# The 120 lowest columns summed by TensorE in frames of four tiles, and a shorter reach of the key comparison

### What does this kernel compute?

```
def _L0_gnn_ref(feat, edge_weight, src, dst):
    loop = jnp.arange(n, dtype=src.dtype)
    s = jnp.concatenate([src, loop]); d = jnp.concatenate([dst, loop])
    w = jnp.concatenate([edge_weight, jnp.ones((n,), feat.dtype)])
    deg_out = jax.ops.segment_sum(w, s, num_segments=n)
    deg_in = jax.ops.segment_sum(w, d, num_segments=n)
    inv_sqrt_out = jnp.where(deg_out > 0, jax.lax.rsqrt(deg_out), 0.0)
    inv_sqrt_in = jnp.where(deg_in > 0, jax.lax.rsqrt(deg_in), 0.0)
    wn = w * inv_sqrt_out[s] * inv_sqrt_in[d]
    def step(h, _):
        agg = jax.ops.segment_sum(h[s] * wn[:, None], d, num_segments=n)
        return ((1.0 - ALPHA) * agg + ALPHA * feat_0, None)
    h, _ = jax.lax.scan(step, feat, None, length=10)
    return h
...
x = _layernorm(x + _L0_gnn_ref(x, edge_weight, src, dst), axis=-1)
x = _layernorm(x + _L1_gnn_ref(x, edge_attr_64, edge_index, ...), axis=-1)
```

### What was edited?

- The lowest 120 columns (24 before) are made by TensorE, from tiles 0 to 159 (0 to 71 before), in batches 80 to 99 of 196 (the last 9 before); in the plan of batches over rounds each of these 20 counts as three. The indirect adds begin at tile 146 (66 before): 237 rounds, of which 36 are sums (257 and 56 before), and the chunk of 20 rounds that looked two tiles ahead and back is gone.
- Four tiles make a frame of 10 columns, counted from the column of the frame's first edge. TensorE sums a frame in two banks; VectorE reads the frame's place in a ring of 58 columns from a register, and adds the two banks there. The columns are stored in five pieces of 24 as they are finished.
- In the folded rounds each edge's key is compared with the 80 keys in front of it (before: with the 256 of its own tile and the one ahead, times a mask). ScalarE's queue loads these 80 keys for every edge, four DMAs for a load; one instruction compares up to 20 tiles, and one reduces them.
- Some checks of the input are added for this and some dropped (`count_reach`, `count_frames`, `count_near(2)`, the unmatched weights); `x` is loaded when the columns are stored, not after the last round.

```diff
--- before.py
+++ after.py
@@ -50,15 +50,24 @@
 AGG = 16 * P
 STREAMS = 4
 
-CHUNKS = [(20, 2), (36, 1), (36, 1), (36, 1), (36, 1), (33, 1), (15, 1), (14, 1), (13, 1), (7, 1), (7, 1), (4, 1)]
-SUM_CHUNKS = 2
-COLS = 24
-COL_TILES = 72
-COL_WIDE = 6
-FIRST_TILE = 66
+CHUNKS = [(36, 1), (36, 1), (36, 1), (36, 1), (33, 1), (15, 1), (14, 1), (13, 1), (7, 1), (7, 1), (4, 1)]
+SUM_CHUNKS = 1
+COLS = 120
+COL_TILES = 160
+COL_AT = 80
+COL_WEIGHT = 3
+FRAME = 4
+FRAME_COLS = 10
+SPAN_RUN = 8
+PIECE = 24
+FIRST_TILE = 146
 FETCH_AT = 12
 HOT_FROM = 15
-LOAD_ROUNDS = (5, 5, 3)
+LOAD_ROUNDS = (3, 3)
+FOLD_LOAD = 5
+REACH = 80
+REACH_FROM = 36864
+REACH_ROW = 808
 FIRST_LOADS = (1, 1, 2)
 TOP_PIECES = ((0, 416), (416, 704), (704, 1024))
...
@@ -1071,15 +1080,32 @@
...
+    COL_BATCHES = range(COL_AT, COL_AT + COL_TILES // HB)
+    HOT_WORK = [sum(COL_WEIGHT if z in COL_BATCHES else 1 for z in range(n + 1)) for n in range(HOT_BATCHES)]
+
     def hots_upto(rnd):
-        return max(0, rnd + 1 - HOT_FROM) * HOT_BATCHES // (ROUNDS - HOT_FROM)
+        part = max(0, rnd + 1 - HOT_FROM) * HOT_WORK[-1] // (ROUNDS - HOT_FROM)
+        return sum(1 for z in HOT_WORK if z <= part)
 
     def hot_tile(n, t):
-        return (COL_TILES + n * HB + t) % TILES
-
-    COL_FROM = HOT_BATCHES - COL_TILES // HB
...
+    STORE_AFTER = {COL_AT + (LAST_FRAME[j] + 1) * FRAME // HB: [] for j in range(PIECES)}
+    for j in range(PIECES):
+        STORE_AFTER[COL_AT + (LAST_FRAME[j] + 1) * FRAME // HB].append(j)
...
-        sp.wait_ge(rows_loaded[0], 16)
+        sp.dma_start(reach_i, bass.AP(dst.tensor, dst.offset + REACH_FROM - REACH, [[REACH_ROW, P], [1, REACH_ROW + REACH]])).then_inc(reach_loaded, 16)
+
+        sp.wait_ge(rows_loaded[0], LOADED[0])
...
-        sp.wait_ge(rows_done, ROUNDS)
+        sp.wait_ge(cols_stored, 16 * PIECES)
...
-        sp.wait_ge(cols_turned, 1)
-        sp.dma_start(dense_v[GROUP_ROW[0]:GROUP_ROW[0] + NT, 0:COLS].rearrange("(h p) c -> p h c", p=P), columns).then_inc(cols_stored, 16)
...
+            if c >= SUM_CHUNKS:
+                for s in range(STREAMS):
+                    at = (CHUNK_AT[c] + s * size + i) * P - REACH
+                    act.dma_start(fold_in[n % 2][:, s * m:(s + 1) * m, :], bass.AP(key_rows.tensor, key_rows.offset + at, [[1, P], [P, m], [1, REACH]])).then_inc(rows_loaded[n % 2], 16)
+                return
             at = (CHUNK_AT[c] + i - near) * P
-            for a, of in enumerate((key_rows,) if c >= SUM_CHUNKS else (key_rows, edge_weight)):
+            for a, of in enumerate((key_rows, edge_weight)):
                 rows = of[at:at + size * STREAMS * P].rearrange("(s e) -> s e", s=STREAMS)[:, 0:(m + 2 * near) * P]
                 act.dma_start(row_in[n % 2][a][:, :, 0:(m + 2 * near) * P], rows.partition_broadcast(P)).then_inc(rows_loaded[n % 2], 16)
...
+                for j in STORE_AFTER[n] if n in STORE_AFTER else []:
+                    act.wait_ge(cols_ready, j + 1)
+                    act.dma_start(dense_v[GROUP_ROW[0]:GROUP_ROW[0] + NT, j * PIECE:(j + 1) * PIECE].rearrange("(h p) c -> p h c", p=P),
+                                  columns[:, :, j % 2 * PIECE:(j % 2 + 1) * PIECE]).then_inc(cols_stored, 16)
...
 
+        def low_places():
+            first = dst_f[0:1, 0:COL_TILES].rearrange("p (f s) -> p f s", s=FRAME)[:, :, 0]
+            v.memset(columns, 0.0)
+            v.tensor_scalar(low_viol[:, 0], dst_f[:, 0:COL_TILES], float(COLS), None, ALU.is_lt)
+            v.tensor_scalar(low_off[0:1, :], first, float(RING), None, ALU.is_ge)
+            dve.wait_ge(turn_bases, 1)
+            link(v.tensor_scalar(low_base, banks[:, 6, 384:384 + FRAMES], float(COLS), None, ALU.min))
+            link(v.scalar_tensor_tensor(low_off[0:1, :], first, float(2 * RING), low_off[0:1, :], ALU.is_ge, ALU.add))
+            v.tensor_tensor(low_w, low_viol[:, 0], w_tab[:, 0:COL_TILES], ALU.mult)
+            v.tensor_tensor(low_rel.rearrange("p (f s) -> p f s", s=FRAME), dst_f[:, 0:COL_TILES].rearrange("p (f s) -> p f s", s=FRAME),
+                            low_base.unsqueeze(2).broadcast_to([P, FRAMES, FRAME]), ALU.subtract)
+            link(v.scalar_tensor_tensor(low_off[0:1, :], low_off[0:1, :], -float(RING), low_base[0:1, :], ALU.mult, ALU.add))
+            link(v.tensor_copy(low_at[0:1, :], low_off[0:1, :]))
...
+        def count_reach():
+            dve.wait_ge(reach_loaded, 16)
+            link(v.tensor_copy(reach_f, reach_i))
+            link(v.tensor_tensor(reach_at[:, 0:REACH_ROW], reach_f[:, REACH:REACH + REACH_ROW], reach_f[:, 0:REACH_ROW], ALU.is_equal))
+            link(v.tensor_reduce(bad[:, 7:8], reach_at[:, 0:REACH_ROW], AX, ALU.add))
...
             is_digit(hot_dst[:, n % 2], dst_lo, QUART).then_inc(hots_made, 1)
-            if n >= COL_FROM:
-                for t in range(HB):
-                    k = hot_tile(n, t)
-                    lo, hi = SPANS[k]
-                    m = hi - lo
-                    if k >= 2:
-                        dve.wait_ge(cols_used, k - 1)
-                    cut(v.scalar_tensor_tensor(col_mask[:, k % 2, 0:m], iota_ps[:, lo:hi], low_dst[:, k:k + 1], w_tab[:, k:k + 1].broadcast_to([P, m]), ALU.is_equal, ALU.mult, accum_out=matched[:, k:k + 1]))
-                    v.tensor_tensor(col_hot[:, k % 2, 0:m, :], hot_hi[:, n % 2, t, 0:NB].unsqueeze(1).broadcast_to([P, m, NB]), col_mask[:, k % 2, 0:m].unsqueeze(2).broadcast_to([P, m, NB]), ALU.mult).then_inc(cols_made, 1)
+            if n in COL_BATCHES:
+                for t in range(0, HB, FRAME):
+                    make_frame(n, t)
+            if n == COL_BATCHES[-1] + 1:
+                add_frame(FRAMES - 1)
+
+        def make_frame(n, t):
+            k = hot_tile(n, t)
+            f = k // FRAME
+            of_frame = slice(k, k + FRAME)
+            same, mask = col_same[:, f % 2], col_mask[:, f % 2]
+            cut(v.tensor_tensor(same, iota_ps[:, 0:FRAME_COLS].unsqueeze(1).broadcast_to([P, FRAME, FRAME_COLS]), low_rel[:, of_frame].unsqueeze(2).broadcast_to([P, FRAME, FRAME_COLS]), ALU.is_equal))
+            cut(v.tensor_tensor(mask, same, low_w[:, of_frame].unsqueeze(2).broadcast_to([P, FRAME, FRAME_COLS]), ALU.mult))
+            for s in range(FRAME):
+                lo, hi = span(k + s)
+                m = hi - lo
+                if k + s >= 2:
+                    dve.wait_ge(cols_used, k + s - 1)
+                v.tensor_tensor(col_hot[:, (k + s) % 2, 0:m, :], hot_hi[:, n % 2, t + s, 0:NB].unsqueeze(1).broadcast_to([P, m, NB]),
+                                mask[:, s, lo:hi].unsqueeze(2).broadcast_to([P, m, NB]), ALU.mult).then_inc(cols_made, 1)
+            if f:
+                add_frame(f - 1)
+
+        def add_frame(f):
+            if f in CLEAR_AT:
+                j = CLEAR_AT[f]
+                dve.wait_ge(cols_stored, 16 * (j + 1))
+                cut(v.memset(columns[:, :, j % 2 * PIECE:(j % 2 + 1) * PIECE], 0.0))
+            at = dve.value_load(low_at[0:1, f:f + 1], min_val=0, max_val=RING - 1)
+            dve.wait_ge(cols_used, (f + 1) * FRAME)
+            for b in range(2):
+                to = columns[:, :, 5 * b:5 * b + RING_ROW - 5][:, :, bass.ds(at, 5)]
+                cut(v.tensor_tensor(to, banks[:, 2 * (f % 2) + b, 0:5 * NB].rearrange("p (d h) -> p h d", h=NB), to, ALU.add))
+            dve.sem_inc(frames_added, 1)
+            for j in range(PIECES):
+                if LAST_FRAME[j] == f:
+                    if j and j % 2 == 0:
+                        cut(v.tensor_tensor(columns[:, :, 0:FRAME_COLS], columns[:, :, 0:FRAME_COLS], columns[:, :, RING:RING_ROW], ALU.add))
+                        cut(v.memset(columns[:, :, RING:RING_ROW], 0.0))
+                    dve.sem_inc(cols_ready, 1)
...
             size, near = CHUNKS[c]
             keys, weights = row_in[load % 2]
             if c >= SUM_CHUNKS:
-
-                e = slice(at * P, (at + 2) * P)
-                for s, t in enumerate(round_tiles(rnd)):
-                    last = v.scalar_tensor_tensor(junk[:, s, 0:2 * P], keys[:, s, e], key[:, t:t + 1], prior_ps, ALU.is_equal, ALU.mult, accum_out=same_before[:, t - SUM_TILES:t - SUM_TILES + 1])
-                last.then_inc(rows_done, 1)
-                dve.wait_ge(rows_done, rnd + 1)
-                m = LOADS[load][2]
-                if at == m - 1:
+                if at == 0:
+                    m = LOADS[load][2]
 
                     def of_load(z, first):
                         cols = z[:, CHUNK_AT[c] - first:CHUNK_AT[c] - first + size * STREAMS]
-                        return cols.rearrange("p (s i) -> p s i", s=STREAMS)[:, :, i + 1 - m:i + 1]
-                    v.tensor_scalar(fold_keep[:, :, 0:m], of_load(same_before, SUM_TILES), 0.0, -1.0, ALU.is_gt, ALU.add)
-                    fold(v.scalar_tensor_tensor(fold_else[:, :, 0:m], of_load(same_before, SUM_TILES), 0.0, of_load(trash, SUM_TILES), ALU.is_gt, ALU.mult))
```

(132 more changed lines are left out.)

75 lines of the change are left out of this document (38 added, 37 removed).

### Where does the old version spend its time?

One profiled execution on the slowest core, in us unless ns is written; L12 is line 12 of the kernel. 1 busy time (PEld: TensorE's weight loads), 2 busy tenths in 40 slices (PEclk: granted clock), 3 DMA queues, 4 the chain that ended last, 5 costly groups with the idle time before them and its releaser, 6 DMA issues.

```text
span 9451.7 us, 147025 instructions
## 1 busy us (share of the span) xinstructions
PE 7974.5 (84%) x50439; PEld 4253.4 (45%) x50439; DVE 4550.7 (48%) x13997; ACT 5553.7 (59%) x7291; POOL 6980.4 (74%) x7533
## 2 busy tenths in 40 slices
PE   3877728999999999999999999999999766666666
PEld 3776613333333333333333333333333456666665
DVE  8999823333333333333333333333333555566666
ACT  2444306888888888888788888888888311111111
POOL 6777766777777777777777777777777577777776
PEclk5555559999999999999999999999999677677776
DMA  9993428999999999999999999999999555555554
GB/s 360 362 346 127 158 34 289 358 341 349 347 339 345 333 352 347 338 344 336 342 346 333 349 335 350 345 338 345 335 346 341 146 146 144 146 145 144 146 143 122
DMA packets 1397635, 2644.38 MB, mean 280 GB/s; under 512 B 684234, under 2 KB 723181, under 8 KB 1396624
## 3 DMA queue, kind: packets, MB, share of 16 engines
q1 hardware_dynamic: 989328, 2214.41, 65.7%
q0 software_dynamic: 233888, 257.77, 10.5%
q10 hardware_dynamic: 173664, 162.70, 5.4%
HBM read 2401.68 MB, written 232.39 MB: 279 GB/s over the span
## 4 chain that ended last, share of the span: by engine, by line
POOL 49%; PE 21%; issue 17%; DVE 9%; DMA 4%; ACT 1%; SPq 0%; DVEq 0%; POOLq 0%; ACTq 0%
POOL arena L1791 32%; PE banks L2636 16%; POOL arena L1807 16%; DVE arena L2128 4%; DVE arena L2199 2%; POOL dense L1760 2%; PE banks L2594 2%; DMA arena<-node_rows,src_idx 2%; PE banks L2698 1%; ACT arena L1842 1%; DVE arena L2218 1%; DMA dense<-arena 1%; PE banks L2691 1%; DMA x_sb<-key_rows 0%; PE banks L2736 0%
## 5 line engine op out<-in xcount | busy, mean ns | idle before, releaser
L1862 ACT ACTIVATE arena<-arena 128x1024 f32<-128x1024 f32 x4900 | 4760.9, 1044 | 1302.1 <-DMA arena<-dense 1252.8
L1791 POOL DMA_INDIRECT arena<-node_rows,src_idx x4528 | 4273.4, 944 | 1401.5 <-issue 1369.6
L2636 PE MATMUL banks<-arena,u_sb 128*64 128x512 f32 x11760 | 2606.7, 594 | 199.5 <-ACT arena L1862 199.4
L2636 PE MATMUL banks<-arena 128*64 128x512 f32 x12000 | 2658.9, 593 | 0.0
L1807 POOL DMA_INDIRECT arena<-kv_rows,src_idx x1563 | 1482.4, 948 | 544.8 <-issue 476.0
L2636 PEld LDWEIGHTS banks<-arena,u_sb 128*64 128x64 f32 x11760 | 859.6, 137 | 1626.1 <-issue 1537.9
L2636 PEld LDWEIGHTS banks<-arena 128*64 128x64 f32 x12000 | 884.0, 137 | 1446.8 <-issue 1369.8
L1760 POOL DMA_INDIRECT dense<-arena x1028 | 1009.5, 982 | 397.5 <-issue 322.4
L2340 DVE TENSOR_SCALAR arena<-banks,step_rel,w_tab 128x64 f32<-128x64 f32 x4538 | 1214.4, 337 | 116.5 <-DVE arena L2351 87.8
L2412 DVE MEMSET arena<- 128x128 f32 x510 | 83.9, 165 | 2003.9 <-PE banks L2691 1999.9
L1944 ACT ACTIVATE banks<-arena 128x64 f32<-128x64 f32 x196 | 44.6, 228 | 1670.8 <-DVEq L2496 1663.8
(11 more groups left out here) (301 smaller groups left out, 5321.4 us busy)
## 6 DMA issues: line engine op xcount, KB each, us to landing
arena<-dense SPq DMA_DIRECT2D x3490, 512.0 KB
dense<-blank SPq DMA_DIRECT2D x8, 13056.0 KB, 109.6
arena<-in_dst_dram SPq DMA_DIRECT2D x195, 512.0 KB
arena<-node_rows,src_idx POOLq DMA_INDIRECT x4528
dense<-blank SPq DMA_DIRECT2D x1, 50000.0 KB, 218.2
arena<-in_edge_attr_dram SPq DMA_DIRECT2D x195, 256.0 KB
x_sb<-key_rows ACTq DMA_DIRECT2D x27, 1792.0 KB
u_sb<-key_rows ACTq DMA_DIRECT2D x22, 1792.0 KB
```

The costliest lines, as they stand in the source:

```text
L1791: gp.indirect_dma_start(out=rows_in[:, n % ROWS, s, :], out_offset=None, in_=rows, in_offset=bass.IndirectOffsetOnAxis(ap=idx.bitcast(U32) ...
L1862: nc.scalar.activation(planes[:, q % PLANES, half, :], ring[:, n % SLOTS, :], ACT.Relu, scale=-1.0 if half else 1.0).then_inc(planes_act, 1)
L2636: done = mm(banks[h * D:(h + 1) * D, sum_slot(k, g), :], u, rows[:, h * 512:(h + 1) * 512], start=first, stop=last, tile_position=(0, h * ...
```

### How fast was the old version?

| | before |
|---|---|
| median of 3 runs | 9453.57 us (9451.56 to 9457.66) |
| the profiled execution, its own time (span) | 9451.7 us |
| PE busy | 7974.5 us (84%) |
| DVE busy | 4550.7 us (48%) |
| ACT busy | 5553.7 us (59%) |
| POOL busy | 6980.4 us (74%) |
| first and last start of an indirect add of a tile (L1760) | 43.5 us, 1438.3 us |
| first dense row loaded by the steps, end of its wait in the chain | about 1461 us (1450.00 + 10.65) |

### What was predicted before the run?

GpSimd's row of indirect adds was taken to set the end of the setup, with about 8000 us behind it untouched. Savings of 102, about 15 and some 8 us made about 125 us: 9330 us, range 9295 to 9385 us.

### Did it help?

Slower: a run takes 1.4% more time than it did.

The changed kernel takes 9587.5 us (median of 4 runs, 9582.2 to 9589.0) where the kernel before, beside it, takes 9452.6 us: the ratio is 1.0144, 95% interval [1.0130, 1.0158]. I had forecast 9330 us.

What follows compares the result with a forecast made beforehand.

Steps and rivals of the forecast that it cites:

- 80 adds fewer: GpSimd's setup path: 20 rounds removed, 80 adds at about 1.27 us each, 102 us less.
- 15 us fewer waits for landings: GpSimd's adds: of 36.7 us waiting for earlier adds to land, about 15 us go, columns no longer stored among sum rounds.
- 8 us fewer for VectorE: GpSimd's adds: the 24.2 us of waits for VectorE shrink by some 8 us.
- priced the frames at 150 us of VectorE's time: VectorE's column work: the frames cost perhaps 150 us, with turns between VectorE and TensorE for each tile.
- the waits would stay hidden: 20 column batches: VectorE may run ahead of GpSimd in the folded rounds, so its waits there should stay hidden.
- The rival: Column batches, 160 passes, two buffers: over 2.5 us a tile, VectorE falls behind, sum rounds start late; 9490 us, slower 0.04.
- The other half of that rival: Matrix clears, sharing DMA engines with 2560 small packets for each load, would hold GpSimd too; same 9490 us, 0.04.
- Issue gaps: GpSimd's adds: each of about 1.27 us includes a gap of 0.32 us, gone with each of 80 adds.
- The comparison: VectorE's folded rounds: one comparison and one reduction of 1600 elements, about 1.9 us each, against 9.5 us for 20 tiles.
- some 120 us were foretold: VectorE's work: some 230 us less over 804 tiles, some 40 us from 80 unsummed tiles, frames costing perhaps 150 us.

### Why was the prediction wrong?

The prediction had GpSimd's indirect adds as what sets the end of the setup, and summed: 80 adds fewer at 1.27 us (102 us), 15 us fewer waits for landings and 8 us fewer for VectorE, so 125 us less and 9330 us. It held the waits of VectorE in the 20 column batches for hidden, as VectorE may run ahead of GpSimd, and priced the frames at 150 us of VectorE's time, with no price for the turns between the engines. Measured were 9587.5 us against 9452.6 us before, 135 us more.

**The step that failed is that the waits would stay hidden.** They did not, and this is the main cause of the loss. The column work costs 209 us: the changed kernel without its masks, frames and column products (its columns stay empty) takes 9378.4 us. Each of its 20 batches is a relay in which VectorE makes one-hots, ScalarE scales them, TensorE multiplies them by the plain products and then turns to the columns, and VectorE waits 6.6 us for that in the batch read from the trace, before the two frames go back and forth. A column batch takes 22.6 us; a plain one, without columns, 5.4 us in the mean. As VectorE also makes GpSimd's indices, GpSimd waited 224 us for it where it had waited 24 us. That the order is to blame, more than the amount of work, two runs show: with the frames made after the next batch's one-hots the kernel took 9467.3 us, and with the frames' products put ahead of the plain ones on TensorE 9473.2 us, 120 and 114 us less with the same arithmetic. The remaining 90 us or so of the 209 us neither takes away. VectorE's own work on the columns, its busy time with them less that without them, is 171 us, not 150 us.

**The trace of before had shown it.** There, 9 column batches ran from 1107.7 to 1248.4 us, 15.6 us each, and VectorE waited 59.2 us for their products, 6.6 us a batch. The waits of 1100 to 1450 us:

```profile
DVE u_sb L2140 <- PE banks L2601: 59.2, 26, 6.4
POOL dense L1760 <- DVEq L2222: 0.3, 1, 0.3
```

It cost nothing then: the second line says that GpSimd waited only 0.3 us for VectorE, as VectorE stood 198 us ahead of it at the end (last plain product of TensorE at 1240.7 us, last add at 1438.3 us). That lead was a number to hold the column stage against. The new stage takes 451 us in place of 141 us, 310 us more, and the plain batches 49 us less (176 in 942 us, 187 in 991 us): 261 us more, against 264 us measured (last plain product at 1504.2 us). A lead of 198 us can't hide that.

**Where the new stage begins there was no lead at all.** VectorE's signals for ready indices and GpSimd's adds, up to the start of the column stage, first of the kernel before (0 to 1101 us), then of the changed one (0 to 561 us):

```profile
L2222 DVEq EVENT_SEMAPHORE  x94: 21/21/21, 42.6 to 1098.5; - x94
L1760 POOL DMA_INDIRECT dense<-arena x797: 952/958/2477, 43.5 to 1100.9; - x200
```

```profile
L2357 DVEq EVENT_SEMAPHORE  x24: 21/21/21, 43.5 to 558.6; - x24
L1820 POOL DMA_INDIRECT dense<-arena x374: 953/958/5892, 44.4 to 560.7; - x187
```

By the loads and rounds of the kernels, 94 signals cover 248 rounds where GpSimd had done 199: 49 rounds of lead. 24 signals cover 98 rounds where it had done 93, and at 559 us it had already waited 1.3 us for the last of them. The plan is one reason. The changed kernel asks for 236 batch units in 222 rounds, 1.06 a round, where before there were 196 in 242, 0.81. Up to there a batch took 5.7 us (80 of them from 105.8 to 558.7 us), which is 6.0 us for a round, more than the 5.1 us that GpSimd needs for its four adds; before it was 4.3 us (5.3 us a batch). Counting a column batch as five units, about what it takes, gave 52 us back (9535.4 us). The other reason is the place: before, the column stage was the end of the batches, now it stands in their middle. No run puts it back at the end, so what the place alone cost is open.

**The rival was the right one, and under-weighted.** The prediction named it: with over 2.5 us for each of the 160 tiles, VectorE falls behind and the kernel is slower, 9490 us, with a chance of 0.04. A tile took 2.8 us (451 us by 160). Even so it put the loss at 37 us, where 135 us were measured. I had estimated 150 us for VectorE's work on the frames and given the turns between the engines no price of their own, though the 15.6 us of the old column batches lay in the trace. The other half of that rival, that the loads would slow the clears of the matrix and these hold GpSimd, did not come: the waits for clears fell from 14.3 to 2.6 us.

**What the adds gave.** The 80 adds fewer did give time, but the 102 us were too much, as the kernel without the column work shows: it took 74.5 us less than the kernel before, not 125 us less. (Its last add starts 194 us after its last plain product, 1364.4 and 1170.2 us, so there the adds do set the end of the setup, as the prediction had it.) Issue gaps fell by 27 us as expected (80 x 0.32 us), but the adds' own time by 40 us and not 77 us, since the mean add took 1.023 us, not 0.982 us. The waits for landings did not fall by 15 us; they rose by 5 us there and by 26 us in the changed kernel; the waits for VectorE fell by 1 us there, not by 8 us. Why the landings cost more is argued from the windows, not tried: before, GpSimd reached the sum rounds when most of their loads were long done; now it is close behind VectorE, and in 1300 to 1400 us, with the DMA engines busy for 0.69 of the time, only 45 adds got out.

**What held, and why it brought nothing.** The comparison is as cheap as estimated, 1.82 us for each of two instructions on 1600 elements (1.9 us foretold), and VectorE's busy time fell by 98 us in all, where some 120 us were foretold. But the plain batches ran no faster for it. 100 to 560 us, first before, then after (busy us of TensorE, its weight loads, VectorE, ScalarE, GpSimd), and after it the wait of ScalarE for issue in the changed kernel:

```profile
100.00:560.00 460.00, 337.34 (x2727) 315.19 (x2728) 436.74 (x1376) 197.27 (x689) 340.43 (x352) 0.53 1.03 367
```

```profile
100.00:560.00 460.00, 319.21 (x2562) 300.14 (x2562) 310.88 (x557) 182.11 (x640) 347.50 (x338) 0.51 1.02 365
ACT arena L1907 <- issue: 60.0, 9, 12.3
```

VectorE has 126 us less to do there, and the scalings (eight to a batch) make 80 batches and not 86. Before, no wait of ScalarE for issue is listed in this stretch; now it stands 60.0 us in the issuing of the new loads of keys, 12.3 us at the longest. That these loads held up the chain of batches ahead of the column stage is argued from this, and what it cost no run shows; that the loads can cost much, the kernel without the column work shows, which took 202 us more with every one of them issued twice.

**A smaller part: ScalarE's queue.** ScalarE issues the stores of the columns and the loads of the keys between its scalings. Behind one store four loads took 17.1 us to issue, and VectorE's longest wait for column products was 21.6 us there, where 6.6 us was the longest with the stores issued by SyncE. With the stores issued by SyncE the kernel took 9567.8 us, 20 us less. The Trainium skill, in "DMA: Bandwidth & Descriptors", section "Issuing engines are not separate DMA queues", says that starting DMAs from several engines saves only the sequencer's time for starting them, usually small beside the DMA itself. Here the trace bears out what is saved and not that it is small: those 17.1 us, for four loads, compare with 15.7 us from issue to landing for the stores (median of the two of 900 to 1000 us).

### What carries over to other kernels?

Work moved from the bounding engine to one that feeds it is free only up to the feeder's lead. Measure that lead where the work is to stand and at the end (here 198 us between the last batch and the last add, but nothing at the place that the new stage was given), and price the moved work by its span in the trace, with all its turns between engines, not by the busy time of its instructions. Where a chain passes through several engines, look in what order each takes its parts: to let the products that someone waits for go first, or to make the next inputs ahead, was worth 114 to 120 us without taking away any work.

### What did the runs show of the hardware?

- The issue of a DMA of many small packets can hold its engine for long. Loads of 320-byte packets took 0.55 us to issue at the median, but 14.6 us at the longest in the column stage, behind a store on the same engine's queue; with the stores issued by SyncE the longest there was 1.3 us. With all loads doubled ScalarE stood 338.7 us in issue, not 103.2 us, and the kernel took 202 us more.
- Small packets cost the DMA engines more for a byte, but the smaller loads cost them less in all: in 0 to 1100 us the queue that carries ScalarE's loads and stores moved 127 MB in 38,763 packets before, for 32.3% of the 16 engines' time, and 34 MB in 150,176 packets after, for 16.4%. A clear of 13 MB landed in 88.7 us at the median, not 109.6 us; packets and bytes changed together, so what each did to the clears is not told apart.
- An indirect add took 0.958 us at the median in all the kernels and up to 7.3 us now and then. The mean rose from 0.982 us to between 1.011 and 1.039 us, with no cause found; doubled loads of keys did not raise it (1.011 us).
